# Products for the softmax maxima over half of TensorE's rows, in alternating halves

### Which function is being tuned?

```python
xn = layernorm(layernorm(x)) * ln_g + ln_b           # 2 batches a core, 256 tokens x 128
cn = layernorm(context) * cln_g + cln_b              # 1601 context rows x 128
q = (xn @ Wq)  -> 16 heads x 256 x 64, scaled by 1/8
k, v = split(cn @ Wkv)                               # 1601 x 64 each, shared by all heads
attn = softmax(q @ k.T)                              # over 1601 keys
out = (attn @ v) @ Wo + (silu(gate) * h) @ Wff2      # h, gate from xn @ Wff1
x = x + tanh(g_xattn) * out
x = x + tanh(g_ffn) * moe(layernorm(x))              # 8 experts, top 2 of the router, gelu
```

### What does the change do?

The products for the maxima contract 64 rows, high keys against high queries, and no longer the low keys. Jobs that stand together alternate between rows 0 to 63 (K1) and rows 64 to 127 (K2, which now has the copy of the high keys there, with the ones and zeros in its rows 0 to 63; the low queries and the shift row of QL are turned over to match). The products for the first round's maxima all use rows 0 to 63. The waits for the low keys and the doubled queries move from the maxima to the scores.

```diff
-                sp.dma_start(K2[b][0:DH, :], K1[b][0:DH, :]).then_inc(k_dup, 16)
+                sp.dma_start(K2[b][DH:P, :], K1[b][0:DH, :]).then_inc(k_dup, 16)
...
-                nc.gpsimd.memset(QL[DH:P, :].bitcast(F32), 0.0).then_inc(ql_zeroed, 1)
+                nc.gpsimd.memset(QL[0:DH, :].bitcast(F32), 0.0).then_inc(ql_zeroed, 1)
...
-                pe.wait_ge(q_dup[0], 16)
                 pe.wait_ge(q_lo, 1)
                 for m in range(GMAX // 2):
                     if m == 0:
-                        pe.wait_ge(k_lo, 2)
+                        pe.wait_ge(k_hi, NK)
...
-                        mm = pe.matmul(PS[...], QH[:, m // 2 * P:(m // 2 + 1) * P],
-                                       K1[0][:, c0:c0 + MW], start=True, stop=True)
+                        mm = pe.matmul(PS[...], QH[0:DH, m // 2 * P:(m // 2 + 1) * P],
+                                       K1[0][0:DH, c0:c0 + MW], start=True, stop=True)
...
-                def side(job, n):
+                def side(job, n, lane=0):
...
-                        mm = pe.matmul(bank[:, 0:w], QH[:, col:col + P], K1[r // G][:, c0:c0 + w], start=True, stop=True)
+                        rows, keys = ((slice(0, DH), K1), (slice(DH, P), K2))[lane]
+                        mm = pe.matmul(bank[:, 0:w], QH[rows, col:col + P], keys[r // G][rows, c0:c0 + w],
+                                       start=True, stop=True)
...
+                def sides(here):
+                    for i, (job, n) in enumerate(here):
+                        side(job, n, i % 2 if job[0] == "max" else 0)
...
                     ahead(s + LAG, 0)
-                    for job, n in jobs[:first]:
-                        side(job, n)
+                    sides(jobs[:first])
                     weigh(s, 0)
                     weigh(s, 1)
                     ahead(s + LAG, 1)
-                    for job, n in jobs[first:]:
-                        side(job, n)
+                    sides(jobs[first:])
```

More of the change, by code:

```diff
@@ L329, in shift_row @@
         def shift_row(r, q):
-            return QL[DH:DH + 1, ring(r)].bitcast(F32).rearrange("o (j r i) -> o j r i", r=4, i=32)[:, :, q, :]
+            return QL[0:1, ring(r)].bitcast(F32).rearrange("o (j r i) -> o j r i", r=4, i=32)[:, :, q, :]
         def first_shift(u):
-            return QL[DH:DH + 1, u * CH:(u + 1) * CH]
+            return QL[0:1, u * CH:(u + 1) * CH]
         def moments(dve, n, eps=EPS):
@@ L392, in dup_keys @@
                     sp.wait_ge(k2_ready, b + 1)
-                    sp.dma_start(K2[b][0:DH, :].bitcast(F32), K1[b][0:DH, :].bitcast(F32)).then_inc(k_dup, 16)
+                    sp.dma_start(K2[b][DH:P, :].bitcast(F32), K1[b][0:DH, :].bitcast(F32)).then_inc(k_dup, 16)
                 def dup_queries(r):
@@ L668, in _ @@
                 pool.drain()
-                nc.gpsimd.memset(K2[0][DH:P, :].bitcast(F32), 0.0)
+                nc.gpsimd.memset(K2[0][0:DH, :].bitcast(F32), 0.0)
                 pool.drain()
-                nc.gpsimd.memset(K2[0][DH:DH + 1, :].bitcast(F32), 1.0).then_inc(k2_ready, 1)
+                nc.gpsimd.memset(K2[0][0:1, :].bitcast(F32), 1.0).then_inc(k2_ready, 1)
                 pool.drain()
@@ L686, in _ @@
                     if k == 0:
-                        nc.gpsimd.memset(K2[1][DH:P, :].bitcast(F32), 0.0)
+                        nc.gpsimd.memset(K2[1][0:DH, :].bitcast(F32), 0.0)
                     elif k == 1:
-                        nc.gpsimd.memset(K2[1][DH:DH + 1, :].bitcast(F32), 1.0).then_inc(k2_ready, 1)
+                        nc.gpsimd.memset(K2[1][0:1, :].bitcast(F32), 1.0).then_inc(k2_ready, 1)
                     pool.drain()
@@ L787, in low_queries @@
                         dve.wait_ge(q_hi, 2 * r + odd + 1)
-                        dst, high = (q[0:DH, ring(r)].rearrange("p (a o n) -> p a o n", o=2, n=N)[:, :, odd, :]
-                                     for q in (QL, QH))
+                        dst, high = (q.rearrange("p (a o n) -> p a o n", o=2, n=N)[:, :, odd, :]
+                                     for q in (QL[DH:P, ring(r)], QH[0:DH, ring(r)]))
                         src = bank[DH * odd:DH * odd + DH, :].rearrange("p (a n) -> p a n", n=N)
@@ L1256, in _ @@
                         c0 = MSTARTS[2 * (m % 2) + half]
-                        mm = pe.matmul(PS[:, PAIR_BANKS[m % 3][half], 0:MW], QH[:, m // 2 * P:(m // 2 + 1) * P],
-                                       K1[0][:, c0:c0 + MW], start=True, stop=True)
+                        mm = pe.matmul(PS[:, PAIR_BANKS[m % 3][half], 0:MW], QH[0:DH, m // 2 * P:(m // 2 + 1) * P],
+                                       K1[0][0:DH, c0:c0 + MW], start=True, stop=True)
                     mm.then_inc(premax_mm, 1)
@@ L1281, in side @@
                             pe.wait_ge(q_dup[r % 2], 16 * (r // 2 + 1))
[L1282 to L1286, removed]
-                        mm = pe.matmul(bank[:, 0:w], QH[:, col:col + P], K1[r // G][:, c0:c0 + w], start=True, stop=True)
+                            pe.wait_ge(k_dup, 16 * (r // G + 1))
+                        rows, keys = ((slice(0, DH), K1), (slice(DH, P), K2))[lane]
+                        mm = pe.matmul(bank[:, 0:w], QH[rows, col:col + P], keys[r // G][rows, c0:c0 + w],
+                                       start=True, stop=True)
                     elif kind == "ff2":
@@ L1368, in scores @@
                             pe.wait_ge(k_dup, 16 * (b + 1))
+                            if b == 0:
+                                pe.wait_ge(k_lo, NK)
+                                pe.wait_ge(q_dup[0], 16)
+                            else:
+                                here = AT[("kv", NK - 1)][1]
+                                pe.wait_ge(job_bank(here)[1], here // JRING + 1)
                     if 2 * s + u >= SRING:
@@ L1450, in ahead @@
                         expert_in(s - NS, u)
-                for job, n in FIRST[:2]:
-                    side(job, n)
+                def sides(here):
+                    for i, (job, n) in enumerate(here):
+                        side(job, n, i % 2 if job[0] == "max" else 0)
+                sides(FIRST[:2])
                 pe.wait_ge(shift_ready, 1)
@@ L1463, in _ @@
                     turn_values(PS[:, V_BANKS[u], :], u).then_inc(v_mm, 1)
-                for job, n in FIRST[2:3]:
-                    side(job, n)
+                sides(FIRST[2:3])
                 for u in range(2):
                     ahead(1, u)
-                for job, n in FIRST[3:]:
-                    side(job, n)
+                sides(FIRST[3:])
                 for s in range(NS):
```

### What did one profiled run look like?

One profiled execution on the slowest core, in us unless ns is written; L12 is line 12 of the kernel. 1 busy time (PEld: TensorE's weight loads), 2 busy tenths in 40 slices (PEclk: granted clock), 3 DMA queues, 4 the chain that ended last, 5 costly groups with the idle time before them and its releaser, 6 DMA issues.

```text
span 400.2 us, 9637 instructions; the slowest of 8 cores (394.0 to 400.2 us)
## 1 busy us (share of the span) xinstructions
PE 346.1 (86%) x3802; PEld 275.0 (69%) x3802; DVE 318.3 (80%) x673; ACT 300.7 (75%) x582; POOL 169.2 (42%) x151
## 2 busy tenths in 40 slices
PE   0489796889989899899999999999868789989995
PEld 0355475668877667687788778778646567978894
DVE  2889794678879788987896798797999888686675
ACT  1475764667898799698978879889779889758782
POOL 3206634586877545564674556555541000000000
PEclk9999998989999999999999999999998999999999
DMA  6433292100010002000000100100000000000000
GB/s 156 144 69 108 34 316 74 29 3 0 3 27 2 2 12 60 3 2 14 16 2 2 29 1 2 28 2 2 2 3 2 2 2 2 0 2 0 15 2 14
DMA packets 6585, 11.86 MB, mean 30 GB/s; under 512 B 1290, under 2 KB 4108, under 8 KB 6540
## 3 DMA queue, kind: packets, MB, share of 16 engines
q1 hardware_dynamic: 5196, 6.98, 7.1%
q0 software_dynamic: 1056, 4.19, 3.7%
q10 hardware_dynamic: 288, 0.07, 0.1%
HBM read 8.00 MB, written 0.26 MB: 21 GB/s over the span
## 4 chain that ended last, share of the span: by engine, by line
PE 53%; DVE 17%; ACT 9%; issue 6%; POOL 5%; DVEq 3%; POOLq 3%; DMA 2%; SPq 1%; ACTq 0%
PE PS L1375 8%; PE PS L1287 7%; PE PS L1376 7%; PE PS L1442 5%; PE PS L1399 4%; PE PS L1424 4%; POOL PL L759 4%; DVE PL L1022 4%; PE PS L1403 4%; PE PS L1401 4%; DVE cm L977 3%; DMA ctx_sb<-ctx_dram 2%; PE PS L1241 2%; PE PS L1319 2%; ACT P L577 2%
## 5 line engine op out<-in xcount | busy, mean ns | idle before, releaser
L759 POOL TENSOR_TENSOR PL<-P,PH 128x640 f16<-128x640 f32 (+1 forms) x91 | 133.6, 1469 | 94.3 <-ACT P L577 90.4
L977 DVE TENSOR_REDUCE cm<-PS 128x1 f32<-128x400 f32 x224 | 118.9, 568 | 24.2 <-PE PS L1287 22.7
L1399 PE MATMUL PS<-VH,PH 128*128 128x65 f16 (+1 forms) x832 | 90.8, 197 | 15.6 <-POOL PL L759 7.6
L1399 PEld LDWEIGHTS PS<-VH,PH 128*128 128x128 f16 (+1 forms) x832 | 75.4, 98 | 38.5 <-issue 14.3
L1375 PE MATMUL PS<-QH,K 128*128 128x512 f32 (+1 forms) x208 | 97.6, 469 | 4.0 <-ACT P L577 2.7
L1401 PE MATMUL PS<-VL,PH 128*128 128x64 f16 (+1 forms) x832 | 89.7, 195 | 0.0
L1403 PE MATMUL PS<-VH,PL 128*128 128x65 f16 (+1 forms) x832 | 89.4, 195 | 0.0
L1022 DVE TENSOR_TENSOR PL<-P,PH 128x384 f16<-128x384 f32 (+2 forms) x104 | 73.6, 707 | 15.1 <-ACT P L569 14.6
L1376 PE MATMUL PS<-QL,K 128*128 128x512 f32 (+1 forms) x208 | 83.2, 400 | 0.0
L573 ACT ACTIVATE PH<-PS 128x512 f16<-128x512 f32 (+1 forms) x104 | 63.0, 605 | 22.1 <-PE PS L1376 21.4
L1403 PEld LDWEIGHTS PS<-VH,PL 128*128 128x128 f16 (+1 forms) x832 | 77.4, 99 | 0.0
(11 more groups left out here) (198 smaller groups left out, 533.5 us busy)
## 6 DMA issues: line engine op xcount, KB each, us to landing
w_raw<-w_dram POOLq DMA_DIRECT2D x2, 2048.0 KB, 16.5
QH<-QH SPq DMA_DIRECT2D x8, 256.0 KB, 2.9
K<-K SPq DMA_DIRECT2D x2, 416.0 KB, 3.9
ctx_sb<-ctx_dram SPq DMA_DIRECT2D x3, 256.0 KB, 6.1
ctx_sb<-ctx_dram SPq DMA_DIRECT2D x1, 768.0 KB, 6.0
wq_sb<-Wq_dram SPq DMA_DIRECT2D x1, 512.0 KB, 8.5
w_raw<-Wff_dram SPq DMA_DIRECT2D x1, 512.0 KB, 8.7
wo_sb<-Wo_dram SPq DMA_DIRECT2D x1, 512.0 KB, 10.3
```

The lines of the kernel that those rows point to most:

```text
L759: nc.gpsimd.tensor_tensor(PL[0:kp, s % PRING, LOWD:GC], P32[0:kp, s % 2, LOWD:GC], PH[0:kp, s % PRING, LOWD:GC], ALU.subtract).then_inc(lo ...
L977: dve.tensor_reduce(cm[:, m // MC, m % MC:m % MC + 1], bank[:, 0:MCHUNKS[m % MC][1]], AX.X, ALU.max).then_inc(free, 1)
L1399: pe.matmul(O[:, half, o0:o0 + DH + 1], hi, VH[0:kp, b, kt, :], start=(kt == 0 and k == 0), stop=False, skip_group_check=True)
```

### How fast was the old version?

| what | value |
|---|---|
| time, median of 3 runs | 401.31 us (399.82 to 402.02) |
| the profiled execution's own time | 401.93 us |
| its span, slowest core | 400.2 us (cores 394.0 to 400.2) |
| PE busy | 346.1 us, 86% |
| PE weight loads busy | 275.0 us, 69% |
| VectorE busy | 318.3 us, 80% |
| ScalarE busy | 300.7 us, 75% |
| GpSimd busy | 169.2 us, 42% |
| chain that ended last: PE, VectorE, ScalarE | 53%, 17%, 9% |

### Faster or slower?

Change in run time: +5.8%.

The changed kernel takes 425.21 us (median of 4 runs) against 401.07 us; the ratio is 1.058 (95% interval 1.052 to 1.063), slower. The span of the slowest core goes from 400.2 to 421.6 us. Ratios leave out executions in which cores ran longer at a lower granted clock: here one of the four, of 450.42 us, and in one experiment (all products in one half) three of four, so that it has a single time and no ratio.

What follows compares the result with a forecast made beforehand. TensorE was taken to bound the attention steps. Passages at 131 groups 46 us, load on entry 7, less 15 overlap, about 10 waits and lighter weighing loads, some 8 record tail: 18 to 20 more, 419 us, range 400 to 436.

Steps and rivals of the forecast that it cites:

- The main mechanism: Attention steps, 131 groups: 64-row products between 128-row ones cost 0.09 us on entry, 0.15 on leaving, 0.11 unhidden load; 46 us.
- 15 us of overlap: Attention steps: in 83 pairs of products for maxima the second runs beside the first, giving back 0.18 us each.
- TensorE bounds the steps: Attention steps: TensorE busy 38.68 of 40 us from 240 to 280 us, so its queue's changes pass on almost in full.
- the weight load that is no longer hidden: Product behind each of 131 groups holds 0.34 us instead of 0.23, so 0.11 each; half again on entry, 7 us.
- the pause on leaving: After a group of 64-row products, the next score product starts 0.15 us late, as read at the transposes of values.
- a tail of the records: Part of the 0.15 us on leaving a group was taken as no real cost; some 8 us deducted.
- TensorE's waits: Attention steps: added queue time fills present waits; with the lighter load of the weighing products, about 10 us deducted.
- waits taken out: Ahead of the first products for maxima: removing waits there gains under 1 us.
- The other side: Gaps at the transposes of values are semaphore waits; only the overlap is left, about 388 us; faster was given 0.14.

### Why the prediction came out as it did

The forecast was 419 us, 400 to 436, slower; measured were 425.21 us against 401.07, so 24.1 us more where 18 to 20 were forecast. The main mechanism came as forecast; several of its terms were mis-sized, and that their sum comes close is in part luck.

- **Main cause: the passage between products over 128 rows and over 64.** At each of the 131 places in the steps where one or two products for maxima stand among full-row products, the half-row product's weight load begins together with its product, and so does that of a full-row score product behind it; between full-row score products a load runs 0.23 us ahead, beside the product in front. The score product ahead of such a place holds the queue 0.32 us instead of 0.23, a product for maxima alone 0.38 instead of 0.18, and a score product behind it 0.34 instead of 0.23. With the products among the steps put back to 128 rows and all else of the change left in, the kernel took 403.46 us, against 400.1 for the kernel before. A short product over 64 rows added to the kernel before took 433.85 us, the same one over 128 rows 412.42: the row count alone is worth 21.4 us. The Trainium skill, "TensorEngine Tiling (Array Packing)", section "Key Properties", says that a change of tiling mode drains TensorE; these distances agree.

- **The overlap came, and was eaten.** The prediction gave the two halves 15 us of overlap. It is complete: a pair holds 0.38 us, as one product does, and with all products in one half it holds 0.56 and the kernel takes 433.06 us (one execution). The Trainium skill, "TensorE: Matmul & The Clock Gate", section "Part 3: Packing small matmuls — row/col tiling", states that products in different row groups run concurrently; the trace agrees. But a pair of full-row products held 0.37 us before the change. So at a pair the overlap of 0.18 is spent on the passage that it needs, and the 48 products that stand alone pay the passage and get nothing.

- **That TensorE bounds the steps held.** The prediction passed on what TensorE gains or loses almost in full. In 70 steps at a granted clock of 0.99 before and 1.00 after, its busy time rose by 20.4 us (176.2 to 196.6), its idle time fell from 10.1 to 5.3, and the steps took 15.6 us more. The experts' stage, where no maxima are made, kept its length.

- **Terms that were mis-sized.** The prediction charged the weight load that is no longer hidden behind a group of products for maxima (0.11 us) at all 131 places; it is paid only where a score product follows, at most 52. The 24 weighing products that follow the other 79 groups hold 0.74 us before and after. Against that it took 8 us off because part of the pause on leaving might be a tail of the records; the distances between starts show that pause in full, and this deduction was wrong. It took 10 us off for TensorE's waits, and they gave 4.8 in those 70 steps. By the measured distances the change is worth 28 us in the queue. The load was charged some 9 us too high (79 x 0.11) and 8 us were taken off wrongly, so these two errors nearly cancel, and that is luck. One place was left out of the sum: the first round's products, ahead of the steps, stand between feed-forward products over 128 rows and took 15.4 us instead of 13.9, where the prediction expected a gain of under 1 us from waits taken out. That it is the same passage is likely, but was not tried.

- **Not foreseen: the clock.** In the traced executions every core of the changed kernel was granted the half clock (1.2 GHz) for 6.8 to 10.2 us between 47 and 61 us. The kernel before had 3.4 us of it on five of its cores between 44 and 54 us, and on two others at 66 to 71 us. Three cores of the changed kernel had it once more at 90 us, and they were the longest: the first 20 steps took 66.4 us on a core with the least of it and 70.3 on the slowest, against 61.4 to 65.1 before. Later it went the other way: between 285 and 303 us every core of the kernel before had it for 3.4 to 10.2 us, and none of the changed kernel had any from 98 us until the last 6 us of its span. Without those last 6 us, the slowest core had 17.0 us at the half clock after and 10.2 before, the mean core 11.1 and 7.7. In the kernel with a short product over 64 rows added, cores with 3.4 us of half clock needed 1.5 us more for the first 20 steps (68.4 and 66.9 us); by that, as an estimate, the clock carries about 3 us of the result on the slowest core. What sets it off was not tried by itself. The change of row count alone doesn't bring it: that kernel had no more of it there than the kernel before (3.4 us on four of its cores). It was longest with all products for maxima in one half, 17.1 to 27.3 us, and absent between 47 and 60 us with full rows among the steps.

- **The other side did not come.** The rival, that the pauses at the transposes are semaphore waits, would have given about 388 us. The added short products rule it out: they differ in nothing but their rows, and took 412.42 us over 128 and 433.85 over 64.

### What carries over to other kernels?

Two products in the two halves of TensorE's rows cost as much as one, but a passage from full to half rows and back costs about 0.3 us here, more than the 0.18 us that one overlapped pair gives back. By these numbers, an estimate that no run here tried, it pays only where several pairs of half-row products stand together, or where a whole stage is made of them. Before a shape is made smaller in a queue of larger ones, look for a place in the trace where that shape already stands between others, and read the distance from start to start on both sides of it. A product left alone between full-row products should keep its full rows.

### What was not expected of the hardware?

The granted clock was at its half level in stretches in which TensorE was busy all the time. After (core 4), full rows among the steps (core 2), and all products in one half (core 2), from 50 to 60 us, columns as above:

```profile
50.00:60.00 10.00, 10.00 (x73) 5.76 (x73) 7.35 (x18) 4.72 (x9) 2.53 (x3) 0.70 0.99 299
```

```profile
50.00:60.00 10.00, 9.30 (x122) 7.10 (x121) 9.90 (x24) 6.43 (x13) 3.31 (x3) 1.00 1.01 295
```

```profile
50.00:60.00 10.00, 9.96 (x44) 5.52 (x45) 7.00 (x16) 3.92 (x8) 2.80 (x2) 0.53 0.99 272
```

With full rows TensorE was busy for 9.30 of 10 us at a clock of 1.00; with alternating halves for 10.00 at 0.70, and with one half for 9.96 at 0.53. Part of the high busy share is the lower clock itself, at which each product takes longer. Just before the fall, from 46 to 49 us, TensorE was busy for 2.29 us on the first of these cores, and for 2.22 on the second, where the clock did not fall; the busy share alone doesn't tell the two apart. A short product over 128 rows held the queue for only 0.03 us, and 0.09 more on the product behind it (0.27 instead of 0.18 where that stood alone), whose load it is too short to hide.
